# Three orders on VectorE, ScalarE and TensorE, and the router's first two turned half blocks inside the last fc2 rows

## The diff under test

VectorE's finish_b of a block's tile 2 moves from the block's end to the next block's start, after the step that releases ScalarE's Exp (in the last block, to behind low_y of tile 3). The last shared gate (gate_sh of block 3, part 2) moves ahead of the wait for the routing matmuls. In the last stage mix(14) moves ahead of last_adds(5), squares 22 and 23 ahead of norm_four(4), and squares 30 and 31 ahead of norm_four(6). The turned halves of the router's first block go into the fc2 rows of the last tile (k == 2 and k == 5); the second block's are turned where the first's were, into banks W[1] and I; and VectorE norms the second block and takes the first block's low parts ahead of finish_b and finish_a of the last block's tiles 1 and 2. ScalarE's high_of(0) now waits for the output projection of tile 2.

```diff
...
         Y, I, O = bank("Y"), bank("I"), bank("O")
         OB = [W[0], O]
         YO = [O, Y]
-        TT = [[X[1], X[0]], [W[1], W[0]]]
+
+        def turned_at(n, k):
+
+            if n == 1:
+                return (W[1], I)[k]
+            return ((X[1], X[0]), (W[1], W[0]))[n % 2][k]
+
         GB = [Y, W[2]]
         H1 = [W[0], W[2]]
         H2 = [W[1], X[0], X[1]]
...
                                    hsT[:, k, :], start=(k == 0), stop=(k == KD - 1))
                 mm.then_inc(ct_done, 1)
 
+            def turn_half(n, k):
+
+                for c in range(CH):
+                    mm = pe.transpose(turned_at(n, k)[:, c * P:(c + 1) * P], vv[n % 2][:, c, k * P:(k + 1) * P], ident)
+                mm.then_inc(tr_done, 1)
+
             def turn_block(n):
                 pe.wait_ge(vf_ready, 4 * n + 4)
-                if n == 0:
-                    pe.wait_ge(s_ready, NB * 8)
                 if n == 1:
+                    pe.wait_ge(t1_done, NB * CH)
+                if n == 3:
                     pe.wait_ge(o_used, NB * CH - 1)
                 if n >= 2:
                     pe.wait_ge(flo_ready, 2 * (n - 1))
                 for k in range(KD):
-                    for c in range(CH):
-                        mm = pe.transpose(TT[n % 2][k][:, c * P:(c + 1) * P], vv[n % 2][:, c, k * P:(k + 1) * P], ident)
-                    mm.then_inc(tr_done, 1)
+                    turn_half(n, k)
 
             def in_three(bk, q, cols):
 
...
                             pe.wait_ge(v_ready, i * 4 + 8)
                             pe.wait_ge(s_ready, i * 8 + 8)
                             x_to_v(0, X[1])
+                        if c == CH - 1 and i == NB - 1 and k == 2:
+                            pe.wait_ge(vf_ready, 4)
+                            pe.wait_ge(s_ready, NB * 8)
+                            turn_half(0, 0)
+                        if c == CH - 1 and i == NB - 1 and k == 5:
+                            pe.wait_ge(ynt_ready, i * 4 + c)
+                            pe.wait_ge(ynl_ready, i * 4 + c)
+                            turn_half(0, 1)
                         if c == CH - 1 and i < NB - 1 and k == 5:
                             pe.wait_ge(ynt_ready, i * 4 + c)
                             pe.wait_ge(ynl_ready, i * 4 + c)
...
                     xbd_of(i + 1, 0)
                     xbd_of(i + 1, 1)
                 else:
-                    turn_block(0)
+                    turn_block(1)
                 yT(i, 3)
                 if i < NB - 1:
                     pe.wait_ge(o_used, i * 4 + 3)
...
                     mm = pe.transpose(I[:, at_:at_ + NE], lgT[n % 2][:, c * P:(c + 1) * P], ident[SL:SL + NE, SL:SL + NE])
                 mm.then_inc(lg_done, 1)
 
-            turn_block(1)
             third_part(0)
             out_proj(NB - 1, CH - 1)
             for n in range(1, NB):
...
             def low(n):
                 for k in range(KD):
                     dve.wait_ge(fhi_ready, 2 * n + k + 1)
-                    dve.tensor_tensor(fr[RO[n]][:, 1, k, :], TT[n % 2][k][:, :], fr[RO[n]][:, 0, k, :].bitcast(F32),
+                    dve.tensor_tensor(fr[RO[n]][:, 1, k, :], turned_at(n, k)[:, :], fr[RO[n]][:, 0, k, :].bitcast(F32),
                                       ALU.subtract).then_inc(flo_ready, 1)
 
             for i in range(NB):
...
                     dve.wait_ge(s_fc1, 16)
                     split(*fc1_split[0], 3)
                 if i > 0:
+                    finish_b(i - 1, CH - 2)
                     finish_a(i - 1, CH - 1)
                 take_ct(i, 1)
                 dve.wait_ge(e_ready, i + 1)
...
                             dve.wait_ge(w2_hi, 3 + k)
                             dve.scalar_tensor_tensor(wout_r[:, 1, k, :], wout_w[:, k, :], nrw[:, k:k + 1],
                                                      wout_r[:, 0, k, :].bitcast(F32), ALU.mult, ALU.subtract).then_inc(w2_lo, 1)
+                    if c == CH - 1 and i == NB - 1:
+                        normed(1)
+                        dve.wait_ge(wsh_hi, 1)
+                        dve.tensor_tensor(wsh[:, 1], w12_sh[:], wsh[:, 0].bitcast(F32), ALU.subtract).then_inc(wsh_lo, 1)
+                        low(0)
                     if c >= 2:
                         finish_b(i, c - 2)
                     if c > 0:
                         finish_a(i, c - 1)
                     elif i == NB - 1:
                         normed(0)
-                if i == NB - 1:
-                    dve.wait_ge(wsh_hi, 1)
-                    dve.tensor_tensor(wsh[:, 1], w12_sh[:], wsh[:, 0].bitcast(F32), ALU.subtract).then_inc(wsh_lo, 1)
-                    normed(1)
-                    low(0)
                 if i < NB - 1:
                     take_xbd(i + 1, 0)
-                finish_b(i, CH - 2)
                 if i < NB - 1:
                     take_xbd(i + 1, 1)
                     dve.wait_ge(hst_ready, i * 2 + 4)
...
             dve.sem_inc(y_used, 2)
 
             low_y(NB - 1, CH - 1)
+            finish_b(NB - 1, CH - 2)
             normed(2)
             low(1)
             finish_a(NB - 1, CH - 1)
...
             one_hots(2)
             one_hots(3)
             gate_sh(3, 1)
+            gate_sh(3, 2)
             dve.wait_ge(inv_done, 2 * NT // KT1)
             rc.mark(dve.tensor_scalar(dst[:, 0, :], I[:, 0:SJ], -2.0 * P, 2.0 * TOK, ALU.mult, ALU.add))
             rc.link(dve.tensor_scalar(dst[:, 1, :], I[:, 0:SJ], 0.0, None, ALU.is_equal))
...
             rc.link(dve.tensor_scalar(dst[:, 3, :], base[:], -1.0, None, ALU.add))
             rc.link(dve.tensor_tensor(dst[:, 1, :], dst[:, 1, :], dst[:, 3, :], ALU.mult))
             dve.tensor_tensor(sidx[:], dst[:, 2, :], dst[:, 1, :], ALU.add).then_inc(sidx_ready, 1)
-            gate_sh(3, 2)
 
             gj = grid.rearrange("p (j e) -> p j e", e=NE)
             link(dve.tensor_tensor(gj, ends.unsqueeze(1).broadcast_to([P, SJ, NE]),
...
             last_adds(4)
             mix(12)
             mix(13)
+            mix(14)
             last_adds(5)
-            mix(14)
             mix(15)
             last_adds(6)
             last_adds(7)
...
 
                 for k in range(KD):
                     act.wait_ge(tr_done, 2 * n + k + 1)
-                    act.activation(fr[RO[n]][:, 0, k, :], TT[n % 2][k][:, :], ACT.Copy).then_inc(fhi_ready, 1)
+                    act.activation(fr[RO[n]][:, 0, k, :], turned_at(n, k)[:, :], ACT.Copy).then_inc(fhi_ready, 1)
 
             def take_first(u):
 
...
                     act.wait_ge(yg_ready, i * 4 + c + 1)
                     act.activation(ygn[:], yg[:], ACT.Square, accum_out=rr[:, 0:1]).then_inc(ssq_ready, 1)
                     if c == CH - 1 and i == NB - 1:
+                        act.wait_ge(o_done, NB * CH - 1)
                         high_of(0)
                     act.wait_ge(rr_ready, i * 4 + c + 1)
                     act.activation(ygn[:], yg[:], ACT.Copy, scale=rr[:, 3:4]).then_inc(ygn_ready, 1)
...
             norm_four(3)
             squares(18, 19, 20, 21)
             silu_sh(7, 1)
+            squares(22, 23)
             norm_four(4)
-            squares(22, 23)
             squares(24, 25)
             norm_four(5)
-            squares(26, 27, 28, 29)
+            squares(26, 27, 28, 29, 30, 31)
             norm_four(6)
-            squares(30, 31)
             norm_four(7)
 
         @block.gpsimd
```

## The computation

```python
def _mamba2(hs, W_in, dt_bias, A_log, D, norm_w, W_out):
    ...
    y = jnp.swapaxes(ys, 0, 1) + D[None, None, :, None] * xh
    yg = y * jax.nn.silu(z)
    yn = yg * jax.lax.rsqrt(jnp.mean(yg * yg, -1, keepdims=True) + EPS) * norm_w
    return yn @ W_out
...
mlp = jax.nn.gelu(hs @ fc1_w + fc1_b, approximate=True) @ fc2_w + fc2_b
return attn + mlp + residual
...
def _L0_ffn_ref(x, gate_w, w1, w2, w3, sw1, sw2, sw3):
    ...
    logits = xf @ gate_w.T
    probs = jax.nn.softmax(logits.astype(jnp.float32), axis=-1)
    topk_p, topk_i = jax.lax.top_k(probs, K)
    ...
    h = jax.nn.silu(h1) * h2
    eo = jnp.einsum('eni,eci->enc', h, w3)
    y = jnp.einsum('enc,ne->nc', eo, comb).reshape(Bq, Tq, Cq)
    sh = jax.nn.silu(xf @ sw1.T) * (xf @ sw2.T) @ sw3.T
    return y + sh.reshape(Bq, Tq, Cq)
x = L0_attn_hidden_states
x = x + _layernorm(_L0_attn_ref(_layernorm(x, axis=-1), ...), axis=-1)
x = x + _layernorm(_L0_ffn_ref(_layernorm(x, axis=-1), ...), axis=-1)
```

## Where the time went without the edit

| before | |
|---|---|
| median of 3 runs | 918.26 us (918.12 to 919.94) |
| profiled execution, its own time and its span | 920.04 us, 918.2 us |
| TensorE (PE) busy | 863.1 us, 94% |
| VectorE (DVE) busy | 632.1 us, 69% |
| ScalarE (ACT) busy | 418.6 us, 46% |
| GpSimd (POOL) busy | 544.6 us, 59% |
| mean granted TensorE clock | 0.985 |

### Its profile

How to read it: one execution, slowest core, us unless ns; L and a number is a source line. 1 busy time by engine, 2 the same in 40 slices (tenths; PEclk the granted TensorE clock), 3 DMA queues, 4 the chain that set the end, 5 groups by cost and what they waited for, 6 DMA issues and landing times.

```text
span 918.2 us, 14570 instructions
## 1 busy us (share of the span) xinstructions
PE 863.1 (94%) x4912; PEld 680.2 (74%) x4921; DVE 632.1 (69%) x1363; ACT 418.6 (46%) x837; POOL 544.6 (59%) x695
## 2 busy tenths in 40 slices
PE   3899999999999999999999999799889999999992
PEld 2669778778778778778778778678667777777781
DVE  4997977877877886886886886978713322333686
ACT  2753653553553553553553552562233333333364
POOL 2288298288288298298298278300157777776343
PEclk9999999999999999999999999899999999999997
DMA  8000100100100100100000032250533322233684
GB/s 266 1 1 1 47 1 1 46 1 1 47 1 1 47 1 1 47 1 1 1 1 1 1 123 64 80 145 24 177 104 104 103 101 102 101 103 98 237 269 153
DMA packets 40714, 59.74 MB, mean 65 GB/s; under 512 B 4631, under 2 KB 31095, under 8 KB 40399
## 3 DMA queue, kind: packets, MB, share of 16 engines
q1 hardware_dynamic: 31003, 36.18, 12.4%
q0 software_dynamic: 6816, 18.62, 6.1%
q10 hardware_dynamic: 2836, 4.18, 1.4%
HBM read 36.55 MB, written 22.41 MB: 64 GB/s over the span
## 4 chain that ended last, share of the span: by engine, by line
PE 65%; DVE 14%; POOL 5%; ACT 4%; issue 3%; DMA 2%; SPq 0%; ACTq 0%; DVEq 0%; POOLq 0%
PE W L783 9%; PE Y L645 6%; PE W L496 4%; PE W L498 4%; PE W L497 4%; PE O L823 3%; PE Y L823 3%; PE W L462 3%; PE I L627 3%; PE I L756 2%; PE X L634 2%; ACT acc L1598 2%; PE X L790 2%; PE W L672 2%; PE O L672 1%
## 5 line engine op out<-in xcount | busy, mean ns | idle before, releaser
L1749 POOL DMA_INDIRECT xl<-normed_x,gidx x71 | 70.0, 985 | 87.9 <-DVE gidx L1273 66.6
L783 PE MATMUL W<-w_s,he_sh 128*128 x284 | 96.0, 460 | 1.7 <-ACT he_sh L1571 1.7
L1066 DVE TENSOR_TENSOR_SCAN mid<-X,ident 128x512 f32<-128x512 f32 x64 | 77.6, 1221 | 19.5 <-PE X L614 17.6
L1763 POOL DMA_INDIRECT routed_y<-ob,sidx x71 | 70.3, 990 | 29.6 <-issue 18.6
L496 PE MATMUL W<-split_h,split_w 128*128 128x512 f32 x176 | 81.1, 461 | 4.9 <-ACT split_h L1413 4.1
L1489 ACT ACTIVATE ygn<-yg 128x512 f32<-128x512 f32 x32 | 20.2, 631 | 142.2 <-POOL yg L1734 142.2
L1290 DVE TENSOR_TENSOR he_sh<-he_sh,W 128x176 f32<-128x176 f32 x71 | 24.0, 338 | 86.7 <-ACT he_sh L1562 78.5
L1562 ACT ACTIVATE he_sh<-W 128x176 f32<-128x176 f32 x71 | 22.5, 317 | 112.4 <-PE W L783 112.4
L498 PE MATMUL W<-split_h,split_w 128*128 128x512 f32 x176 | 69.5, 395 | 0.0
L645 PEld LDWEIGHTS Y<-xdt,M 128*128 128x128 f32 x512 | 59.6, 191 | 13.4 <-issue 9.2
L783 PEld LDWEIGHTS W<-w_s,he_sh 128*128 128x128 f32 x284 | 53.6, 190 | 21.2 <-issue 2.4
(11 more groups left out here) (318 smaller groups left out, 2659.9 us busy)
## 6 DMA issues: line engine op xcount, KB each, us to landing
yl<-routed_y SPq DMA_DIRECT2D x32, 256.0 KB, 3.8
xa<-x SPq DMA_DIRECT2D x8, 512.0 KB, 3.9
w_s<-w SPq DMA_DIRECT2D x1, 2816.0 KB, 11.0
mixed_x<-xa SPq DMA_DIRECT2D x5, 512.0 KB, 2.9
xa_rest<-mixed_x SPq DMA_DIRECT2D x5, 512.0 KB, 6.2
out<-xa_rest SPq DMA_DIRECT2D x20, 128.0 KB, 3.4
normed_x<-v SPq DMA_DIRECT2D x4, 512.0 KB, 2.9
normed_x<-hs_sh SPq DMA_DIRECT2D x4, 512.0 KB, 2.8
```

The source lines that it names most:

```text
L783: mm = pe.matmul(bk[:, 0:w], xT[:, k, :], w12_s[:, k, cols], start=(k == 0), stop=(k == KD - 1))
L1066: dve.tensor_tensor_scan(L[:, h, :], X[(h + 1) % 2][:, :], ident4[:, :, :].rearrange("p c t -> p (c t)"), 0.0, ALU.mult, ALU.add).then_inc ...
L1749: pool.indirect_dma_start(xl[:, n % XL, :], None, xn_dram, column(gidx, n)).then_inc(s_g[n % XL], 16)
L1763: pool.indirect_dma_start(yr_dram, column(sidx, n), ob[:, n % 4, :], None).then_inc(s_sc[n % 4], 16)
```

## Timing with the edit

The kernel now needs 1.3% less time.

The changed kernel takes 907.05 us (median of 4 runs, 906.48 to 908.10) against 918.19 us before (4 runs, 915.13 to 919.94): a ratio of 0.9873, 95% interval 0.9841 to 0.9904, or 11.1 us less. The profiled execution has a span of 904.7 us and took 906.48 us; that of before took 920.04 us. So the two traces lie 13.5 us apart, 2.4 us more than the medians.

What follows compares the result with a forecast made beforehand. The prediction took TensorE (94% busy) to bound the kernel except at stage borders, four of which the change acts at. Its four terms summed to 918.3 - 9.9 = 908.4 us, range 904.5 to 912.5.

Steps and rivals of the forecast that it cites:

- Block borders: Seven block borders: finish_b of tile 2, moved behind VectorE's split of hsT, delays nothing TensorE reaches within the slack; -4.0 us.
- Router's start: Turned halves fill TensorE's last fc2 rows; VectorE paces the stretch but loses about 1 us idle and some slow finish_b; -1.4 us.
- Last shared gate: Before L732: the 2.7 us wait and half-clock matmuls go, but the first gather's landing caps the gain at 2.0 us; -1.2 us.
- Last stage: Kernel's end: squares 30 and 31 ahead of norm_four(6) let GpSimd's last scales and the last norm start earlier; -3.3 us.

Runs made afterwards that it cites:

- the first four experiments: Changed kernel with last shared gate put back (908.66 us); that plus 11 matmuls (907.98); finish_b of tile 2 put back (910.51); last stage's orders put back (910.14).

## Looking back

### Why the prediction came out as it did

The forecast was 908.4 us (904.5 to 912.5), a gain of 9.9 us in four terms; 907.05 us was measured, a gain of 11.1. The main cause is what it named first and last: instructions that nobody needed yet stood in an engine's list ahead of ones that the slowest chain waited for. Undone one at a time from the changed kernel, the order at the block borders costs 3.5 us by the medians (910.51), the order of the last stage 3.1 us (910.14), and the place of the last shared gate 1.6 us (908.66). Taking out the fourth part, the turned halves with the orders around them, left 906.21 us, no slower than 907.05.

**Block borders, forecast -4.0 us: right in size, only half right in mechanism.** VectorE ran finish_b of tile 2 between the two copies of xbd and held up the split of hsT. With that moved, TensorE's waits for the split (4.1 us before, 4.3 us with the step put back alone) vanish. The claim that the moved step "delays nothing that TensorE reaches" was wrong. At the last border TensorE needs 3.19 us from the third xbd projection to the first split matmul (507.50 to 510.69 us), 4.29 before (512.31 to 516.60). That is 1.1 us, not 0.57: the first output projection had also stood still, behind low_y, which the old order put behind finish_b too (VectorE ended it at 514.2 us, TensorE went on at 514.38). Then 0.5 us goes back, as VectorE's dt chain now sets the pace: at six borders TensorE waits 0.5 us for partsT, at the last one 0.59 us for cT. VectorE's timeline in the changed kernel shows the order that does it:

```profile
505.54 0.43 DVE L935 COPY xbd<-X 128x264 f32<-128x264 f32 x1 [0.29 <-PE X L495]
505.89 1.22 DVE L949 TENSOR_TENSOR M<-hsT,high 128x1024 int32<-128x1024 int32 x1
507.02 0.68 DVE L1008 TENSOR_TENSOR yn_r<-W,yn_r 128x512 fp32r<-128x512 f32 x1
507.63 1.21 DVE L955 TENSOR_TENSOR split_h<-hsT,M 128x1024 fp32r<-128x1024 f32 x1
...
510.49 0.41 DVE L1000 TENSOR_SCALAR o<-o,mv,r 128x256 f32<-128x256 f32 x1
```

What is left, 0.6 us a border, is about what VectorE itself no longer idles there: 0.63 us for GpSimd's r and 0.16 us for cT before, 0.29 us now.

**Router's start, forecast -1.4 us: this step failed.** It counted about 1 us of VectorE's idle and the slow finish_b as gained. The stretch from VectorE's state additions of the last tile to the fifth turned block took 22.9 us before, 22.5 in the changed kernel, and 22.0 with this part taken out: the part itself costs about 0.5 us there. The idle to be gained was not the order's. The only idle of that size in the stretch is the 0.98 us that VectorE waited for the last output projection, which TensorE ran at half clock until 587.5 us; with the old order put back, half clock ended at 581.1 us and VectorE did not wait there at all. That VectorE paces the stretch was right, and it is why filling TensorE's idle is worth nothing here. VectorE's work did not shrink either. finish_b got cheap (its first two operations 0.40 and 0.42 us, before 1.11 and 1.47), but normed(1) took its place beside GpSimd's yg and needs 2.28 us where it took 1.37, and VectorE stands idle for 1.10 us ahead of it, until the turned half is done. GpSimd's tiny rr operation (128x1, for the scale of ygn) takes 1.88 us in place of 0.19, so the last ygn came 3.7 us earlier where its square came 5.4 us earlier. With the subtraction for wsh moved ahead of normed(1) rr took 0.33 us, yg 2.57 us, and the kernel 907.12 us: no gain.

The Trainium skill, page "SBUF — State Buffer", section "Who interferes with whom", says that VectorE and GpSimd hold a shared pair of ports as an exclusive lock and that issue order decides who blocks. The trace agrees on the lock: rr, begun at 572.24 us, ends at 574.12, right after VectorE's subtraction of two SBUF tiles (572.44 to 574.07). On issue order this pair decides nothing, since rr is recorded 0.2 us ahead of the subtraction, while the end of normed(1) still ran. The pair of the other run agrees: there the subtraction began first (569.43 us) and ended at 571.55, and yg, begun at 570.13, ended at 572.70.

**Last shared gate, forecast -1.2 us: near, but by luck, from two wrong inputs.** The forecast held that the first gather would land 5.3 us after its issue, no earlier than 667.3 us, and so cap the gain at 2.0 us, less something for the clock. There is such a cap, but it lies elsewhere: the 5.3 us belong to a later gather, started at 670.6 us. In the changed kernel TensorE turns the first tile 3.4 us after its gather starts (656.22 to 659.64), of which it waits 0.51 us for it. From the index to that turn it takes 4.6 us (from 655.05), where the kernel before took 8.5 (660.85 to 669.32): 3.9 us between the two traces. The other wrong input was to count 1.8 us of half-clock matmuls behind the wait as the edit's. They were a property of one execution: with the gate put back alone, the same wait of 2.65 us was followed by full clock (2.86 us for twelve matmuls, where the kernel before took 4.55), and the index was 6.8 us ahead of the turn. So the order is worth 2.2 us by the traces and 1.6 by the medians. The landing put too late took off about what the half clock had put on.

**Last stage, forecast -3.3 us: right in size, and the limit it named holds.** Putting the old order back costs 3.1 us by the medians, and the wait of 3.00 us ahead of the last norm returns. The forecast had GpSimd begin the last scales as soon as the scales before them ended, and so they do (the scales before end at 896.41 us):

```profile
896.42 0.19 POOL L1792 TENSOR_SCALAR r<-sm 128x4 f32<-128x4 f32 x1
```

They then take 3.5 us to their end where they took 2.9 before, so the last norm starts 3.5 us behind the norm ahead of it (896.45 and 899.97 us), before 5.9. Of the 3.6 us gained in the stage by the traces these are 2.4; the other 1.2 had come before, at the norm ahead of the last, while the forecast put all 3.3 us in the last norm.

**What the sum left out.** The parts undone singly make 8.2 us of the 11.1 measured. But the kernel before, run beside these three, had a median of 917.61 us, 0.6 us under the 918.19 beside the changed kernel. Counted against the runs beside them the three parts cost 4.0, 3.7 and 2.2 us, 9.9 in all. That leaves 1.2 us, or 2.0 if the fourth part is counted at the 0.8 us that the kernel gained without it; the intervals of these ratios are 2 us or more to either side, so the remainder is not clear of noise.

Lower clock may be in the 11.1 us too. In the kernel before TensorE's mean granted clock from 576 to 594 us is 0.81, in the changed one 1.00:

```profile
576.00:594.00 18.00, 13.70 (x85) 1.00 0.33 113
```

The step to 1.00 is not the edit's. With the gate or the last stage put back, where the order at this place is the changed kernel's, it is 0.91, and the stretch takes the same 22.5 us. Half clock cost time there only in the kernel before, where it lasted long enough to make VectorE wait (the 0.98 us above). Over the whole kernel, the seven runs of before beside the first four experiments have mean clocks of 0.985 to 0.990; the one at 0.985 took 919.60 us and the one at 0.990 took 917.07, but the fastest, 916.93 us, had 0.987. The changed kernel's runs have 0.992 or 0.993. How much of the gain is clock was not tested and stays open.

### What to carry to other kernels

For each wait of the engine that sets the pace, look not at the releaser alone but at what stands ahead of it in its own list: anything there that nobody needs yet is the wait's real cause, and moving it is free until the next chain becomes the slowest (here 0.5 of 1.1 us came back within a block). Filling idle time of the busiest engine was worth nothing in the stretch that another engine paced; find that engine first, count the time its operations will take beside their new neighbours, and before an idle is counted as gained, see whether a stretch at lower clock made it. In the last rounds of a pipeline, start what feeds the longest latency (here the squares for GpSimd's scales) ahead of work whose result is not waited for.

### What the runs showed of the hardware

- A standstill of TensorE of 2.65 us was followed by full clock in one execution (12 matmuls in 2.86 us) and in another, of the kernel before, by half clock, 1.2 GHz (4.55 us). In the first block, too, the mean clock from 20 to 60 us was 0.96 in seven traces and 1.00 in that of the kernel with finish_b put back, which was 1.8 us ahead of the kernel before there. A single trace can so show 1 to 2 us that no edit made. The Trainium skill, page "TensorE: Matmul & The Clock Gate", section "What's actually happening", calls the number of matmuls that run at the lower clock when a kernel starts "run-variable". The traces agree in kind for a place inside the kernel: behind the same wait of 1.90 us at the router's start, the clock from 576 to 594 us was 0.91 with the gate put back and 1.00 in the changed kernel.
- GpSimd's first indirect gather takes 1.44 or 1.45 us in the five traces in which the last shared gate stands ahead of the index chain, and 2.03 us in the three in which it stands behind it, the kernel before among them. The cause was not isolated.
- A short standstill can be missing among the waits: the 0.5 us of the output projection behind low_y is in no row of TensorE's waits, as the projection before it is drawn until 514.25 us (512.31 and 1.94) and the next matmul starts at 514.38. It is seen in the distance from start to start (2.07 us, 1.58 in the changed kernel).
